# The Hadamard fold of the down weights: the second and third block level as GpSimd sums instead of TensorE products

**Profiler page.** How to read it: one execution, slowest core, us unless ns; L and a number is a source line. 1 busy time by engine, 2 the same in 40 slices (tenths; PEclk the granted TensorE clock), 3 DMA queues, 4 the chain that set the end, 5 groups by cost and what they waited for, 6 DMA issues and landing times.

```text
span 266.8 us, 4127 instructions
## 1 busy us (share of the span) xinstructions
PE 201.9 (76%) x1552; PEld 163.0 (61%) x1552; DVE 180.3 (68%) x408; ACT 131.9 (49%) x198; POOL 64.1 (24%) x65
## 2 busy tenths in 40 slices
PE   2775796894747668578988977889676976859993
PEld 2671185661426555457776866677555966758993
DVE  1538848784596797696679998656676855855344
ACT  4449746635293566272589462379653124311320
POOL 3025014100775303311110421310412211441001
PEclk9997579798897998689999999999999999997999
DMA  6599999969800232431000200100000010000101
GB/s 208 169 249 254 263 318 322 325 182 314 214 2 0 44 116 74 104 93 28 0 0 2 59 4 0 43 0 0 2 0 0 2 39 1 2 1 0 42 0 39
DMA packets 35348, 23.47 MB, mean 88 GB/s; under 512 B 1536, under 2 KB 34560, under 8 KB 35328
## 3 DMA queue, kind: packets, MB, share of 16 engines
q1 hardware_dynamic: 33024, 19.47, 26.8%
q10 hardware_dynamic: 2304, 3.74, 4.4%
HBM read 15.86 MB, written 7.34 MB: 87 GB/s over the span
## 4 chain that ended last, share of the span: by engine, by line
PE 39%; DVE 31%; ACT 8%; DMA 8%; issue 7%; POOL 5%; SPq 0%; POOLq 0%; DVEq 0%; ACTq 0%
PE bank L975 12%; DMA k_stack<-qk_scratch 5%; PE bank L1145 4%; PE bank L1254 4%; PE bank L1103 3%; PE bank L1163 3%; DVE scaled L749 3%; PE bank L1056 3%; DVE qmax L752 3%; DVE x L726 2%; PE bank L1086 2%; DVE stats L717 2%; POOL rstd L370 2%; PE bank L1069 2%; DVE quant L762 2%
## 5 line engine op out<-in xcount | busy, mean ns | idle before, releaser
L534 ACT ACTIVATE probs<-bank 128x512 f32<-128x512 f32 x64 | 37.4, 596 | 41.4 <-PE bank L1086 37.9
L771 DVE TENSOR_REDUCE rowmax<-bank 128x2 f32<-128x512 f32 x64 | 42.8, 686 | 11.0 <-PE bank L1069 10.2
L975 PE MATMUL bank<-x2t_hi,w_hi 128*128 128x256 f32 x128 | 38.7, 303 | 0.0
L975 PE MATMUL bank<-x2t_hi,w_lo 128*128 128x256 f32 x128 | 36.2, 283 | 0.0
L975 PE MATMUL bank<-x2t_lo,w_hi 128*128 128x256 f32 x128 | 36.2, 283 | 0.0
L1069 PE MATMUL bank<-k_stack,q_stack 96*128 96x256 bf16 x128 | 28.7, 315 | 8.2 <-DMA k_stack<-qk_scratch 5.0
L1086 PE MATMUL bank<-q_stack,k_stack 112*128 112x256 bf16 x128 | 26.4, 290 | 4.4 <-ACT probs L534 4.4
L975 PEld LDWEIGHTS bank<-x2t_hi,w_hi 128*128 128x128 f32 x128 | 24.5, 191 | 1.2 <-issue 0.8
L370 POOL TENSOR_TENSOR rstd<-vareps,minus_half 128x2 f32<-128x2 f32 (+1 forms) x13 | 9.0, 690 | 67.6 <-DVE vareps L722 50.6
L975 PEld LDWEIGHTS bank<-x2t_lo,w_hi 128*128 128x128 f32 x128 | 24.5, 191 | 0.1
L975 PEld LDWEIGHTS bank<-x2t_hi,w_lo 128*128 128x128 f32 x128 | 24.2, 189 | 0.0
(11 more groups left out here) (135 smaller groups left out, 489.3 us busy)
## 6 DMA issues: line engine op xcount, KB each, us to landing
qk_scratch<-qk_terms SPq DMA_DIRECT2D x16, 192.0 KB, 3.3
q_stack<-qk_scratch SPq DMA_DIRECT2D x8, 384.0 KB, 4.6
k_stack<-qk_scratch SPq DMA_DIRECT2D x8, 384.0 KB, 5.8
qk_scratch<-qk_terms SPq DMA_DIRECT2D x16, 128.0 KB, 2.9
w_raw<-in_w_gate_up ACTq DMA_DIRECT2D x4, 512.0 KB, 6.0
qk_scratch<-qk_terms SPq DMA_DIRECT2D x16, 64.0 KB, 3.4
side_t<-in_side_cols SPq DMA_DIRECT2D x1, 1024.0 KB, 6.7
x_tok<-in_x_rows SPq DMA_DIRECT2D x1, 1024.0 KB, 9.8
```

The source lines that it names most:

```text
L534: nc.scalar.activation(probs[:, g % RING, :], turned_ps[g % 2][:], ACT.Exp, scale=SCALE).then_inc(exp_done, 1)
L771: nc.vector.tensor_reduce(out=rowmax[:, b % 2, :, h], in_=score_ps[g % 2][:].rearrange("p (t n) -> p t n", t=TT), axis=AX.X, op=ALU.max).t ...
L975: last = nc.tensor.matmul(dst, w, m, start=(i == 0), stop=(i == n - 1))
```

**Timings so far.**

| what | before |
|---|---|
| time, median of 3 runs | 272.6 us |
| span of the profiled execution (its own time was not recorded apart; the runs took 272.18, 273.19 and 272.6 us) | 266.8 us |
| TensorE products busy | 201.9 us, 76% |
| VectorE busy | 180.3 us, 68% |
| ScalarE busy | 131.9 us, 49% |
| GpSimd busy | 64.1 us, 24% |
| stretch 68 to 120 us (round 1): TensorE, VectorE, ScalarE, GpSimd busy | 35.2, 40.6, 28.3, 21.8 us of 52 |
| the same stretch: granted TensorE clock | 0.87 |
| chain that ended last: TensorE, VectorE, ScalarE, DMA, issue, GpSimd | 39, 31, 8, 8, 7, 5% |

**Task.**

```python
x = layernorm(x + attn(x, w_q, w_k, w_v, w_o))
x = layernorm(x + xattn(x, side, ctx))          # quantised gate/up and down products
hidden = silu(x @ W1.T) * (x @ W3.T)            # [4, 256, 1024]
hidden = fwht(hidden)                           # H hidden / 32, 1024 = 8 blocks of 128
x = layernorm(x + hidden @ W2.T)
```

**Modification.** All three block levels are now GpSimd operations on halves of the weights: raw to sum, sum to raw, raw to sum, two operations a level. Each output block then needs one product for its high and one for its low part. ScalarE makes one rounded Hadamard matrix instead of two signed ones. The slots of the sums, the splits, the fold's products, and the loads and splits of the gate and up weights are moved.

```diff
-            had_signed = sb("had_signed", [P, 2, P], f32r, prep)
+            had_round = sb("had_round", [P, P], f32r, prep)
...
-        W1_LOAD_SLOTS = ((1, 7), (1, 9))
-        W1_HI_SLOTS = ((1, 1), (1, 5), (1, 11), (1, 12))
-        W1_LO_SLOTS = ((1, 5), (1, 7), (1, 11), (1, 12))
-
-        W2_SUM_SLOTS = ((0, 10), (1, 1))
-        W2_HIGH_SLOT = (0, 15)
-        W2_SPLIT_SLOTS = ((1, 2), (1, 4))
-        W2_SLOTS = tuple((1, h) for h in (5, 6, 7, 9, 10, 12, 13, 14))
+        W1_LOAD_SLOTS = ((1, 10), (1, 11))
+        W1_HI_SLOTS = ((1, 1), (1, 7), (1, 14), (2, 1))
+        W1_LO_SLOTS = ((1, 9), (1, 11), (1, 14), (2, 1))
+
+        W2_SUM_SLOTS = ((1, 0), (0, 11), (1, 4), (1, 2), (1, 5), (1, 8))
+        W2_HIGH_SLOT = (1, 6)
+        W2_SPLIT_SLOTS = ((1, 8), (1, 9))
+        W2_SLOTS = ((1, 7), (1, 8), (1, 9), (1, 10), (1, 12), (1, 13), (1, 14), (2, 0))
...
-            def sum_w2(minus):
-
-                raw = w2_raw[:].rearrange("p (g two) d -> p g two d", two=2)
-                pool.wait_ge(w2_loaded, 32)
-                if minus:
-                    pool.wait_ge(w2_summed, 1)
-                nc.gpsimd.tensor_tensor(w2_sum[:].rearrange("p (g two) d -> p g two d", two=2)[:, :, minus],
-                                        raw[:, :, 0], raw[:, :, 1],
+            def sum_w2(i):
+
+                level, minus = divmod(i, 2)
+                src, dst = ((w2_raw, w2_sum), (w2_sum, w2_raw), (w2_raw, w2_sum))[level]
+                near = 1 << level
+                src, dst = (a[:].rearrange("p (g two s) d -> p g two (s d)", two=2, s=near) for a in (src, dst))
+                if level == 0:
+                    pool.wait_ge(w2_loaded, 32)
+                else:
+                    pool.wait_ge(w2_summed, 2 * level)
+                nc.gpsimd.tensor_tensor(dst[:, :, minus], src[:, :, 0], src[:, :, 1],
                                         ALU.subtract if minus else ALU.add).then_inc(w2_summed, 1)
...
-                    for e in range(2):
-                        nc.scalar.activation(had_signed[:, e, :], had_sb[:], ACT.Copy, scale=1.0 - 2.0 * e)
-                    act.wait_ge(w2_summed, 2)
+                    nc.scalar.activation(had_round[:], had_sb[:], ACT.Copy)
+                    act.wait_ge(w2_summed, 6)
...
-                    for i in range(j % 2, FT, 2):
-                        sign = bin(i // 2 & j // 2).count("1") % 2
-                        for part in (w2_sum_hi, w2_sum_lo):
-                            last = nc.tensor.matmul(ffn_ps[j % 2][:, 0:D], had_signed[:, sign, :], part[:, i, :],
-                                                    start=(i < 2 and part is w2_sum_hi),
-                                                    stop=(i >= FT - 2 and part is not w2_sum_hi))
-                    last.then_inc(w2_turned, 1)
+                    nc.tensor.matmul(ffn_ps[j % 2][:, 0:D], had_round[:], w2_sum_hi[:, j, :], start=True, stop=False)
+                    nc.tensor.matmul(ffn_ps[j % 2][:, 0:D], had_round[:], w2_sum_lo[:, j, :], start=False,
+                                     stop=True).then_inc(w2_turned, 1)
```

**Estimate beforehand.** The quantised MLP's chain across engines, not TensorE, was taken to set round 1's end. 4.5 + 1 - 2.6 - 1 = 1.9 us turned 272.6 into 274.5 us, range 270.0 to 279.0.

**Effect.** The kernel now needs 3.1% more time.

| | before | after |
|---|---|---|
| time, median | 272.39 us (4 runs, 270.08 to 273.19) | 278.48 us (4 runs, 276.16 to 279.82) |
| span of the profiled execution | 266.8 us | 277.5 us (that run took 279.25 us) |
| TensorE products busy | 201.9 us | 203.0 us, with 48 products fewer |
| GpSimd busy | 64.1 us | 73.5 us |
| granted TensorE clock, 68 to 120 us | 0.87 | 0.71 |

The ratio of after to before is 1.031, with a 95% interval of 1.018 to 1.044; the medians differ by 6.1 us, or 2.2%. Executions of one kernel spread by 2% and more, and the ratios given here leave out runs more than 1.5% above the fastest of their kernel, so a ratio need not be the quotient of the medians.

A forecast was written before the change was run, and what follows sets the result against it.

The forecast's parts named there:

- Up products 4.5 us later: Round 1: up products, behind a fold slot that waits for both splits, start at 96.3 us instead of 91.81, 4.5 later.
- Three quarters of two groups, 2.6 us saved: Two TensorE fold slots on round 1's chain, 1.7 us each, shrink from 8 products to 2, saving 1.3 us each.
- About 1 us more of stretched VectorE steps: Round 1: more GpSimd operations beside the chain stretch more VectorE steps, adding about 1 us.
- ScalarE no longer holds its exponentials, 1 us back: Earlier than the splits: ScalarE's exponentials no longer wait for the sums at the end of round 0, perhaps 1 us saved.

**Why the prediction was wrong.**

It foresaw the direction and the wait, and was wrong in size: 274.5 us forecast, 278.5 measured, +1.9 us forecast and +6.1 found. The step that failed is the saving of 2.6 us from shorter fold groups, of which the runs found nothing; it also had no term for products at a lower clock.

The main cause of the measured outcome is the GpSimd work that the change puts into round 1 beside the chain of the quantised MLP, which sets the length of the round: four more operations of 2.35 us each, and the ones that the fold waits for placed later. The chain pays for it either as a wait or as stretched VectorE steps. At the up products it is a wait: TensorE sat idle for 4.42 us behind the two splits, and the up products came 25.82 us into the round instead of 21.30. At the end of the round it is a stretch: the normalising step of sequence 0 took 2.72 us instead of 0.73, since a weight split, moved from slot 11 to slot 14, started 0.09 us before it. GpSimd work of the same amount, added to the kernel before with its fold products already cut to sixteen, and read by nobody, took the time from 272.9 to 275.7 us. With the cut products, that is 4.9 us over before's 270.8 us on that chip, of the 6.1 us of the whole change. The other side of the account, fewer products, is worth nothing: with the products cut alone the kernel was at 1.003 of before (0.998 to 1.008) on one chip and 1.017 on another.

- **"Up products 4.5 us later."** Held: 25.82 - 21.30 = 4.52 us. It came from the last sum, the rounding copy and the two splits in a row, 2.32, 1.92 and twice 2.36 us on the chain of waits. (Between the second traces of the two kernels the difference was 27.36 - 21.06 = 6.3 us; after's second execution ran its first output products at the lower clock. That 4.5 was met to a tenth is partly luck of the pair.) It was not a cost that could be taken away by itself: with the fold slots moved behind the splits the up products came 4.5 us sooner (23.53 against 28.02 us into the round), but VectorE's steps ahead of the step that reads their result, stretched from 0.17 to 1.57 and from 0.29 to 1.77 us by the same splits, kept back all but 1.6 us of it. The four times of that kernel, 271.15 to 280.51 us, spread too widely to tell more.

- **"Three quarters of two groups, 2.6 us saved."** This is the step that failed. The products are gone, and the kernel with only this edit did not get faster. The prediction took each group on the chain of waits as if nothing ran beside it. At the first group VectorE was as long: in before the group ended at 100.19 us and VectorE's step for the next products at 100.13, and with the products cut TensorE waited 1.27 us for that step. At the second group 1.3 us were saved and lost again just ahead of it, 0.8 us of them because the division of the heads took 2.34 us beside a weight split instead of 1.52. It also assumed the clock of the rest unchanged. The rest ran more often at the lower level: the granted clock from 68 to 120 us was 0.87 and 0.84 in two traces of before and 0.66 and 0.70 in two with the products cut alone, and sixteen probability products at the end of the round took 1.93 us instead of 1.07. With the products made four times over in the new order the time was unchanged (277.5 against 277.5 us), so in that kernel 48 products were free. The Trainium skill, in "TensorE: Matmul & The Clock Gate", Part 1, says that the throttled state is the default and that activity releases it; by that rule, thinning out the products of a stretch that has idle time puts its clock at risk. The trace of the kernel with the products cut agrees: TensorE was busy for 5.51 us from 110 to 120 us, and the granted clock was 0.50. Filling only after's long wait for the splits with products raised the clock from 83 to 100 us from 0.56 to 0.82 and saved nothing, since what the chain ran next was not bound by it.

- **"About 1 us more of stretched VectorE steps."** Right in mechanism, wrong in size and place. The step x alone grew by 2.0 us. Against it, two stretches of before disappeared, because the weight splits beside them had moved: the rounding in slot 11 took 0.47 us instead of 2.09 and the division of the heads behind it 0.29 instead of 1.52. The part from the up to the down products is 2.2 us shorter (18.79 against 21.00; against before's second trace, 19.62, it is 0.8 us). That the two stretches made it so is read from the traces, not tested. The forecast priced the number of operations and did not look at which VectorE step stands beside each new slot. When that weight split was held back until x was written, x took 0.73 us again, and the next small step, 0.17 us long, took 1.89 us. The Trainium skill, in "SBUF — State Buffer", section "SBUF: two separate sides", tells of a port pair that GpSimd shares with those VectorE operations that run in a 2-port mode or have two SBUF inputs, as an exclusive lock for a whole instruction: the later one is blocked, not slowed. The trace agrees: the first of x's two instructions took 2.40 us and the second 0.40, so that x ended 0.47 us after the split, and the row maximum, which reads PSUM, kept 0.69 us beside the two fold splits.

- **"ScalarE no longer holds its exponentials, 1 us back."** Not seen. From the first output product of sequence 0 to the second power step of GpSimd it took 7.45 us in before (70.51 to 77.96) and 7.46 in after (73.06 to 80.52). The chain did not pass through ScalarE there.

Put together for round 1, between the first traces: +4.5 for the wait, -2.2 for the middle part, +2.0 for the stretched x, +1.5 for products at the lower clock behind x, and +0.3 for a split of a fold result that VectorE now does ahead of reading the down products, together 6.1 of the 6.2 us. The last two are also what the kernel with the products cut alone loses in this part (10.99 - 9.14 = 1.85). But before's second trace lost 1.0 us to the lower clock there too, so not all of it belongs to the change.

Behind round 1 the prediction had no term, and both traces of after took 2.0 us more there than both of before; 1.6 us of it are the same products at a lower granted clock, 0.72 instead of 1.00 or 0.80. With the weight split held back until x was written, this loss was gone (145.11 us behind round 1, in before 144.85). All these pieces come to more than the 6.1 us between the medians, because both traced executions of before were quick ones, by about 4 us against their medians.

What stays open: how the rest, between the 1.016 of the kernel with extra GpSimd work and the 1.023 to 1.031 of the full change, divides between the order of waits and the clock; the two were never run on one chip. It is open too why the clock behind round 1 differs, and whether cutting products alone costs time: on one chip it clearly did, on the other the interval takes in no change.

**What to carry to other kernels.**

GpSimd, with little to do, is not a free engine: here work moved to it from TensorE was paid for by VectorE steps that ran beside it. Before moving such work one should read, for each new slot, which VectorE step stands there and whether the chain goes through it. A wait and a stretch can hide each other, so removing one of them alone tells less than it seems. A row on the chain of waits is worth what it lasts only if nothing as long runs beside it: look up when the other input of the next step was ready. And products taken from a stretch in which TensorE already idles can bring its granted clock down.

**What the runs showed of the hardware.**

- One and the same program had other clocks in other executions: from 70 to 75 us the granted clock was 0.86 and 0.62 in two traces of after, 1.00 and 0.93 in two of before, ahead of all fold products. Ten output and residual products took 2.4 us there in before (1.13, 0.43 and 0.88), at a granted clock of 1.00. In the first trace of the kernel with only its fold products cut, whose program is the same up to there, they took 4.4 us (2.08, 0.85 and 1.45), at 0.53. Nineteen runs of before on one chip ranged from 267.48 to 274.11 us, so a difference of 2 us between two single executions can be chance.
- In before, a GpSimd operation over 128 x 1024 elements held a VectorE step of two elements per partition for 2.30 us; the same step took 0.17 us in the next round, with GpSimd idle. A step of one element per partition was not held: it took 0.14 us at 107.57 us in after, with a split of 2.35 us running from 106.87.
- Two GpSimd operations of 128 x 512 in a row, 1.26 and 1.31 us, held the two instructions of x one each: 1.33 and 1.35 us instead of 0.40. Beside one operation of 2.34 us the first took 2.40 us and the second 0.40.
